# A decoder layer on eight cores: a few steps of a written-out order change places

## The chip, the cores and the metric

One Trainium2 chip; the program runs on all 8 cores, each with 4 of the 32 batch items, and no core talks to another. The metric is the device time of the slowest core in microseconds (us), as a median of runs. TensorE (PE in the profile) multiplies matrices, VectorE (DVE), ScalarE (ACT) and GpSimd (POOL) work on vectors, SyncE (SP) issues most of the DMAs. Each engine takes its instructions in the order in which they were written, and waits on semaphores.

## The reference

A pre-norm decoder layer on x of 32 x 100 x 256 (float32), with 16 heads of width 16:

```python
x = x + self_attention(layernorm(x))             # causal, rotary q and k, 100 tokens
x = x + cross_attention(layernorm(x), ctx, ctx)  # 361 context rows, biases
x = x + soft_moe(layernorm(x))                   # below
```

```python
xn, sn = rmsnorm(x) * gamma, rmsnorm(slot_embeds) * slot_gamma
logits = einsum('bnd,esd->bnes', xn, sn)          # 8 experts x 128 slots
dispatch = softmax(logits, axis=tokens); combine = softmax(logits, axis=all slots)
slots = einsum('bnd,bnes->besd', xn, dispatch)
eo = gelu(slots @ w1 + b1) @ w2 + b2              # per expert, hidden 1024
out = einsum('bmd,bnm->bnd', eo, combine)
```

## The kernel before, in words

There are two parts. `attention_and_routing` does both attentions for the core's four batch items and the first step of the routing; `experts` then runs over the eight experts, with all four items at once. A float32 value is held as a rounded part and what is left of it (hi and lo), and most products are three passes over these.

The order of the work in the first part is written out by hand. Each engine has a list of stages, (function, lag, place). `stages` (L44) goes through turns -2 to 10; in each turn it sorts the list of all parts by place, a number between 0 and 1, and calls each function for batch item turn - offset - lag, if that is 0 to 3. The offset is 0 for self attention, 4 for cross attention (CROSS), 7 for routing (ROUTE). `places` (L395 to L398) turns a string of labels into evenly spaced places: `sa` for self attention, `cx` for the context's keys and values, `xa` for cross attention, `rt` for routing. So in a turn self attention of one item, the context of the same item, or the scores of cross attention of one item and the values of the item before it, are woven into each other. An engine's own order is the only thing that the list sets; all else is set by semaphores. Equal places keep the order of the list.

What stands in the turns that matter here, with the profile's lines:

- Turns 0 to 3: self attention, and the context's keys and values. PE: `s_scores` (mx, L622 and L625), `s_scores_t` (st, L637 to L640), `s_weigh_values` (pv, L650), `s_project_out` (L550), projections (L550). SP: `place` (L481) copies q into a block form with DMAs, `place_k` (L524) the keys.
- In turns 3 to 6 the query of cross attention is made one turn ahead: `project_q` (L550), `c_transpose_q` (L738, PE), `c_round_q` (L1279, ACT), `c_leave_q` (L1053, DVE), and then eight DMAs of `c_place_q` (L503, SP) and four of `place_q_lo` (L1429, POOL). The first score of the next turn waits for all of them.
- Turns 4 to 7: `c_scores` (mx, L766) makes the scores of one head in PSUM, `c_find_max` (L1063, DVE) takes the maximum of each row: 16 of both in a turn, two PSUM banks, so score h waits for maximum h - 2. When all 16 are there, `c_transpose_max` (L748, PE), `c_make_shift` (L1069, DVE) and the DMA of `place_shift` (L508, SP) bring the maxima to where the next turn's transposed scores need them.
- Turns 5 to 8, for the item before: `c_scores_t` (st, L784, 12 units), `c_exponentiate` (L1289, ACT), `c_weigh_values` (pv, L798). Unit u of st waits for exponential u - 2. A pv is a group of matmuls with 32 columns of weights each, one per head; the trace shows eight weight loads (two per head) for it.
- Also in turns 5 to 8, once each: `transpose_slots` (L832, PE; four transposes of 128 x 128), `round_slots` (L1344, ACT), `leave_slots` (L1111, DVE).
- Also in turns 6 to 9, once each: `c_add_to_x` (L1096, DVE), which ends cross attention for an item; `route_moments` (L56 to L60 and L1121, DVE, four short instructions), `route_root` (L65 and L67, ACT, two), `normalise` (L72 to L78 and L1127, DVE, five), `transpose_xn` (L845, PE).
- At the start of turns 5, 6 and 7, `spare_products` (L555) puts four matmuls that nobody reads in front of the first score and of the first st, once 15 of the 16 maxima (11 of the 12 exponentials) of the turn before are done.
- `token_logits` (L86) and `find_max` (L93), turns 9 and 10, at the places of FILLING (L405).
- Turn -1, ACT: `round_weights` (L1184) and `round_context` (L1246); `leave_context` on POOL (L1419) and DVE (L1018) takes what is left of each half of the context.

`spare_products` changes nothing in the result. The lists themselves are in L880 to L900 (PE), L1150 to L1169 (DVE), L1375 to L1392 (ACT).

Of the kernel before, what the change touches and what calls it, by code (L numbers as in the profile page):

```python
# [16 lines left out]
B = B_ALL // CORES  # L17
# [20 lines left out]
def places(labels):  # L38

    names = labels.split()  # L40
    return {name: (n + 0.5) / len(names) for n, name in enumerate(names)}
# [54 lines left out]
def expert_rows(shared):  # L96

    kept, dispatch, dispatchT = shared
    return (kept[:, 0:B * S].rearrange("p (b s) -> p b s", b=B), dispatch[:, 0:B * S].rearrange("p (b s) -> p b s", b=B),
            dispatchT[0:S, 0:B * P].rearrange("s (b p) -> s b p", b=B))  # L100


def attention_and_routing(nc, x_dram, ctx_dram, w, consts, p, x, ident, snT_store, xnT_hi, xnT_lo, xn_tokens, first):


    with ExitStack() as ctx:
# [23 lines left out]
        slots = stage_1f.rearrange("p (e d) -> p e d", e=E)  # L130
# [7 lines left out]
        kept_logits, dispatch, dispatchT = expert_rows(first["shared"])  # L138
# [21 lines left out]
        W_QK0, W_QK1, W_SV, W_K, W_V, W_O, W_Q, W_XO, W_1 = range(1, 10)  # L160
# [47 lines left out]
        o = sb("o", [S, D])  # L208
# [33 lines left out]
        scale = norm_term[0:S, 0:B]  # L242
# [146 lines left out]
        def rotation(t, which):  # L389
# [4 lines left out]

        sa = places("v q max k back st0 o xn st1 mx0 qk st2 pv0 out mx1 pv2 pv1 st3 mx2 pv3 mx3")  # L395
        cx = places("k0 k1 v0 v1 v2")
        xa = places("pv11 mx0 max mx1 back mx2 xn mx3 o mx4 st0 mx5 st1 q mx6 st2 pv0 pv1 mx7 st3 mx8 st4 qT pv2 mx9 pv3 st5 out st6 mx10 pv5 pv4 mx11 st7 mx12 st8 pv6 pv7 slots mx13 st9 mx14 st10 pv8 st11 mx15 pv10 pv9")
        rt = places("xn _ _ dispatch _ _ _ _ moments scale _")  # L398
        STEPS = (-2, ROUTE + B + 1)
# [4 lines left out]

        FILLING = (((B - 2, xa["o"] + 0.001), (B - 2, xa["o"] + 0.003)), ((B - 2, xa["out"] + 0.002), (B - 2, 1.0)),  # L405
                   ((B - 2, xa["out"] + 0.003), (B - 1, rt["xn"] + 0.001)), ((B - 1, xa["back"] + 0.002), (B - 1, 1.0)))

# [4 lines left out]
        def of(stage, *which):  # L412
            return lambda b: stage(b, *which)
# [5 lines left out]
        def only(batch, stage, *which):  # L419

            return lambda b: stage(*which) if b == batch else None
# [124 lines left out]
        def _(pe):  # L546
# [321 lines left out]
            def token_logits(b):  # L868
# [3 lines left out]
                else:  # L872
# [8 lines left out]
                         (s_transpose_k, 0, sa["k"]), (s_transpose_back, 2, sa["back"]), (s_transpose_xn, -1, sa["xn"]),  # L881
                         (s_transpose_o, 2, sa["o"]), (project_qk, -1, sa["qk"] - 0.091), (s_project_out, 2, sa["out"] - 0.052),
                         (only(B - 3, bias_values), 2, sa["pv3"] + 0.001)]
            for t in range(NT):
# [5 lines left out]
                          (c_transpose_o, 2, xa["o"]), (c_project_out, 2, xa["out"]), (c_transpose_xn, -1, xa["xn"]),  # L890
                          (project_q, -1, xa["q"]), (c_transpose_q, -1, xa["qT"])]
            cross_part += [(of(c_scores, h), 0, xa[f"mx{h}"]) for h in range(H)]
# [3 lines left out]
            route_part = [(transpose_xn, 0, rt["xn"]), (first_logits, 0, xa["back"] + 0.001), (first_transpose, 0, xa["out"] + 0.001)]  # L896

            route_part += [(only(turn, token_logits, b), 0, place) for b, ((turn, place), _) in enumerate(FILLING)]
            pe.wait_ge(early_in[0], 2 * 16)
# [4 lines left out]
        def _(dve):  # L904
# [241 lines left out]
            def find_max(b):  # L1146
# [18 lines left out]
            cross_part += [(only(0, square_mean), -1, xa["mx15"] + 0.001), (only(0, refine_slots), 0, xa["mx2"])]  # L1165
            route_part = [(leave_xnT, 0, rt["xn"]), (route_moments, -1, rt["moments"]),
                          (normalise, -1, rt["scale"]), (first_max, 0, xa["back"] + 0.001),
                          (invert_first_sum, 0, xa["o"] + 0.002)]
            route_part += [(only(turn, find_max, b), 0, place) for b, (_, (turn, place)) in enumerate(FILLING)]  # L1169
            stages([(0, self_part), (CONTEXT, context_part), (CROSS, cross_part), (ROUTE, route_part)], *STEPS)  # L1170

        @block.scalar
        def _(act):
# [193 lines left out]
            def copy_first(b):  # L1367
                if b == 0:
# [8 lines left out]
                         (only(0, round_weights, W_SV), -1, sa["xn"]),  # L1377
                         (only(0, round_context, 0), -1, sa["xn"]), (only(0, round_weights, W_K), -1, sa["xn"]),
                         (only(0, round_weights, W_V), -1, sa["xn"]),
# [6 lines left out]
            cross_part = [(c_copy_o_raw, 2, xa["pv11"] - 0.026), (round_slots, 1, xa["slots"]), (c_round_oT, 2, xa["o"]), (only(B - 1, round_w1), 2, xa["out"] + 0.002),  # L1386
                          (c_round_xnT, -1, xa["xn"] - 0.013), (c_round_q, -1, xa["qT"]), (c_root, -2, xa["st11"] + 0.001),
                          (only(0, root_slots), -1, xa["mx15"] + 0.002), (only(0, scale_slots), 0, xa["st1"])]
            cross_part += [(only(0, square_slots, i), -1, xa[f"st{3 * i}"]) for i in range(E // 2)]
            cross_part += [(of(c_exponentiate, u), 1, xa[f"st{u}"]) for u in range(UNITS)]  # L1390
            route_part = [(round_xnT, 0, rt["xn"]), (route_root, -1, rt["moments"]), (first_exp, 0, xa["o"] + 0.001),
                          (copy_first, 0, xa["out"] + 0.001)]  # L1392
# [588 lines left out]
```

## Time and profile before

| | us |
|---|---|
| median of 3 runs | 408.57 (408.37 to 410.77) |
| the profiled execution | 409.2 |
| its span, slowest core (core 3) | 407.4 |
| spans of the 8 cores | 402.2 to 407.4 |
| PE busy | 369.7 (91% of the span) |
| DVE busy | 262.4 (64%) |
| ACT busy | 220.3 (54%) |

The span goes from the first instruction to the last one on the slowest core; 1.8 us of the profiled execution lie around it. A busy PE is not one at its peak. Where the profile tells of the granted clock, 1.00 is 2.4 GHz and 0.50 is 1.2 GHz.

### The profile page before, as it was taken

Reading aid. Unit: us, or ns where it says so; the run is one execution under the profiler, and the core shown is the slowest. Engines: PE = TensorE matmul, PEld = TensorE weight load, DVE = VectorE, ACT = ScalarE, POOL = GpSimd, SP = SyncE. Lnnn points to the kernel's source line nnn. Section 1 sums busy time; section 2 is a strip of 40 time slices with the busy share of each in tenths; the row PEclk is TensorE's granted clock in tenths of the full one; section 3 lists DMA queues with packets and bytes.
Section 4 is the critical chain, followed back from the end, with each engine's and each line's share of the span. In section 5 each row is a group of like instructions: output and inputs, shape, how many; then the busy total and the mean of one; then the engine's idle time right before and its main releaser. Section 6 shows DMA issues by size and latency. Waiting matters only on the chain.

```text
span 407.4 us, 7335 instructions; the slowest of 8 cores (402.2 to 407.4 us)
## 1 busy us (share of the span) xinstructions
PE 369.7 (91%) x2728; PEld 318.1 (78%) x2728; DVE 262.4 (64%) x513; ACT 220.3 (54%) x410; POOL 126.6 (31%) x160
## 2 busy tenths in 40 slices
PE   2677988978899898988999999999999999999995
PEld 1565877855677676657898998998989989989894
DVE  4655666477446775487668568666685686666824
ACT  4324435753344454645936828559368285593840
POOL 8934423275022200001061250610612506106430
PEclk9999999989569998999999999999999999999999
DMA  6877555332620200303221133023311330230001
GB/s 185 174 171 138 124 130 178 74 108 63 138 62 10 62 12 12 105 0 117 103 104 57 61 114 108 11 107 105 103 60 58 116 105 11 109 105 2 0 2 40
DMA packets 17980, 34.04 MB, mean 84 GB/s; under 512 B 8144, under 2 KB 12472, under 8 KB 15768
## 3 DMA queue, kind: packets, MB, share of 16 engines
q1 hardware_dynamic: 17432, 32.74, 28.2%
q0 software_dynamic: 512, 0.82, 0.8%
q8 instruction: 22, 0.36, 0.4%
q14 instruction: 14, 0.11, 0.1%
HBM read 23.63 MB, written 0.41 MB: 59 GB/s over the span
## 4 chain that ended last, share of the span: by engine, by line
PE 53%; DVE 1%; issue 1%
PE ex_p_e L1645 22%; PE ex_p_h L1630 22%; PE ex_p_c L1661 3%; PE ex_p_l L1593 2%; PE ex_p_x L1611 2%; PE ex_p_l L1611 2%; PE ex_p_l L1601 1%; DVE ex_slots_lo L1720 0%; DVE ex_y L1756 0%; PE ex_p_c L1655 0%; DVE x_all L1763 0%; DVE ex_eo L1752 0%; DVE ex_inv L1761 0%; DVE ex_eo L1766 0%; DVE w_store L1743 0%
## 5 line engine op out<-in xcount | busy, mean ns | idle before, releaser
L1630 PE MATMUL ex_p_h<-ex_slots_hi,w_store 128*128 128x512 f32 x256 | 79.7, 392 | 0.0
L1645 PE MATMUL ex_p_e<-ex_w_hi,ex_h_hi 128*128 128x256 f32 x256 | 72.5, 283 | 0.0
L1645 PE MATMUL ex_p_e<-ex_w_hi,ex_h_lo 128*128 128x256 f32 x256 | 71.9, 281 | 0.0
L1645 PE MATMUL ex_p_e<-ex_w_lo,ex_h_hi 128*128 128x256 f32 x256 | 71.9, 281 | 0.0
L1728 DVE TENSOR_TENSOR ex_h_lo<-ex_h,ex_h_hi 128x512 fp32r<-128x512 f32 x64 | 43.3, 696 | 21.6 <-ACT ex_h_hi L1837 21.6
L1836 ACT ACTIVATE ex_h<-ex_p_h,b 128x512 f32<-128x512 f32 x64 | 44.2, 691 | 19.7 <-PE ex_p_h L1630 14.3
L1630 PEld LDWEIGHTS ex_p_h<-ex_slots_hi,w_store 128*128 128x128 f32 x256 | 47.5, 188 | 9.2
L1630 PE MATMUL ex_p_h<-ex_slots_lo,w_store 128*128 128x512 f32 x128 | 49.9, 390 | 0.0
L1645 PEld LDWEIGHTS ex_p_e<-ex_w_hi,ex_h_hi 128*128 128x128 f32 x256 | 48.3, 189 | 0.3
L1645 PEld LDWEIGHTS ex_p_e<-ex_w_hi,ex_h_lo 128*128 128x128 f32 x256 | 48.3, 189 | 0.3
L1645 PEld LDWEIGHTS ex_p_e<-ex_w_lo,ex_h_hi 128*128 128x128 f32 x256 | 48.3, 189 | 0.0
L1837 ACT ACTIVATE ex_h_hi<-ex_p_h,b 128x512 fp32r<-128x512 f32 x64 | 43.6, 681 | 0.0
L1063 DVE TENSOR_REDUCE k_rot<-p_s 100x1 f32<-100x361 f32 x64 | 32.3, 525 | 13.5 <-PE p_s L766 9.2
L1867 POOL CAST ex_combine_hi<-ex_combine 128x400 fp32r<-128x400 f32 x8 | 4.1, 517 | 113.4 <-ACT ex_combine L1821 113.4
L1876 POOL CAST ex_eo_hi<-ex_eo 128x258 fp32r<-128x258 f32 x30 | 27.7, 922 | 26.7 <-DVE ex_eo L1752 26.7
L1289 ACT ACTIVATE eT<-p_e 120x400 f32<-120x400 f32 (+1 forms) x48 | 22.9, 504 | 19.8 <-PE p_e L784 19.4
L1752 DVE TENSOR_TENSOR ex_eo<-ex_p_e,b 128x256 f32<-128x256 f32 x32 | 13.6, 424 | 30.6 <-PE ex_p_e L1645 30.6
L1630 PEld LDWEIGHTS ex_p_h<-ex_slots_lo,w_store 128*128 128x128 f32 x128 | 24.0, 188 | 5.5
L1878 POOL TENSOR_TENSOR ex_eo_lo<-ex_eo,ex_eo_hi 128x258 fp32r<-128x258 f32 x30 | 24.1, 803 | 2.4
L1743 DVE TENSOR_TENSOR w_store<-w_raw,w_store 128x2048 fp32r<-128x2048 f32 x8 | 21.6, 2703 | 0.0
L1827 ACT ACTIVATE ex_slots_hi<-ex_p_x,gamma_col 128x512 fp32r<-128x512 f32 x8 | 5.5, 688 | 26.8 <-PE ex_p_x L1611 26.8
L1836 ACT ACT_TABLE_LOAD x8 | 10.3, 1283 | 17.8 <-PE ex_p_e L1645 17.8
(287 smaller groups left out, 817.4 us busy)
## 6 DMA issues: line engine op xcount, KB each, us to landing
w_raw<-in_ffn_w_dram SPq DMA_DIRECT2D x16, 1024.0 KB, 5.0
qm_hi<-c_q_hi SPq DMA_DIRECT2D x32, 50.0 KB, 2.0
shared<-in_ctx_t_dram SPq DMA_DIRECT2D x4, 362.0 KB, 5.0
k_store<-c_k_hi SPq DMA_DIRECT2D x16, 90.5 KB, 2.1
b<-in_ffn_b_dram SPq DMA_DIRECT2D x8, 128.0 KB, 3.0
w_raw<-in_ffn_slots_dram SPq DMA_DIRECT2D x1, 1024.0 KB, 6.6
qm_hi<-s_q_hi SPq DMA_DIRECT2D x16, 50.0 KB, 3.5
qm_lo<-s_q_lo SPq DMA_DIRECT2D x16, 50.0 KB, 2.5
```

The source lines that it names most:

```text
L1063: dve.tensor_reduce(c_nmax[:, h:h + 1], p_s[h % 2][0:S, 0:SC], X, ALU.max, negate=True).then_inc(c_max_ready, 1)
L1289: act.activation(eT[0:nk, u % ER].rearrange("k h q -> k (h q)"), p_e[u % 2][0:nk, 0:HP * S], ACT.Exp).then_inc(c_e_ready, 1)
L1611: mm = pe.matmul(to[:, b * P:(b + 1) * P], xn_tokens[:, b, c * P:(c + 1) * P], dispatchT[:, b, :], start=True, stop=True)
L1630: mm = pe.matmul(p_h[m % 3][:, 0:R], w[:, c, cols], a[:, c, :], start=n == 0, stop=n == 3 * DC - 1)
L1645: mm = pe.matmul(p_e[b % 2][:, 0:D], a[:, m, rows], w[:, m, :], start=m == 0 and n == 0, stop=m == HC - 1 and n == 2)
L1728: dve.tensor_tensor(h_lo[:, m, :], h[:, (HC * e + m) % 3, :], h_hi[:, m, :].bitcast(F32), ALU.subtract).then_inc(h_split, 1)
L1743: dve.tensor_tensor(first["w1_lo"][:], w1_raw[:].rearrange("p a b -> p (a b)"), first["w1_hi"][:].bitcast(F32), ALU.subtract).then_inc(w1_ ...
L1752: dve.tensor_tensor(eo[:, b, 0:D], p_e[b % 2][:, 0:D], b2[:, e % 2, :], ALU.add).then_inc(e_ready, 1)
L1836: act.activation(h[:, (HC * e + m) % 3, :], p_h[m % 3][:, 0:R], ACT.Gelu, bias=b1[:, e, m:m + 1]).then_inc(h_ready, 1)
L1837: act.activation(h_hi[:, m, :], p_h[m % 3][:, 0:R], ACT.Gelu, bias=b1[:, e, m:m + 1]).then_inc(h_ready, 1)
L1876: pool.tensor_copy(eo_hi[:, b, :], eo[:, b, :]).then_inc(eo_split, 1)
L1878: pool.tensor_tensor(eo_lo[:, b, :], eo[:, b, :], eo_hi[:, b, :].bitcast(F32), ALU.subtract).then_inc(eo_split, 1)
```

## The change

Labels change places, and some stages get another offset from their label. No instruction is added or taken away, and no wait is added. The orders of SP and of POOL come out as they were. What changes in the order of the instructions:

- PE, turns 1 to 4: the last transposed score of self attention (st3) comes ahead of pv2 and pv1 (in turn 4 score 13 of cross attention comes between these two). `s_project_out` comes two or three stages earlier (turns 2 to 5). `c_transpose_q` comes ahead of a score instead of behind it (turns 3 to 6; in turns 5 and 6 ahead of a transposed score too).
- PE, turns 5 to 8: `transpose_slots` comes between pv6 and pv7 instead of behind both; st10 comes ahead of score 14 instead of behind it.
- DVE, turns 6 to 8: `route_moments` comes right behind `c_add_to_x`, ahead of maxima 10, 11 and 12 instead of behind them; `normalise` comes ahead of `leave_slots` and maximum 13 instead of behind them.
- ACT, turns 6 to 8: `route_root` ahead of exponential 8 instead of behind it. Turns 5 and 6: `c_round_q` ahead of exponential 4 instead of behind it.
- ACT, turn -1: `round_context` of the first item behind two `round_weights` (W_K, W_V) instead of ahead of them.
- `token_logits` gets another place twice, but passes nothing on its engine by it.

```diff
-        sa = places("v q max k back st0 o xn st1 mx0 qk st2 pv0 out mx1 pv2 pv1 st3 mx2 pv3 mx3")
+        sa = places("v q max k back st0 o xn st1 mx0 qk st2 pv0 out mx1 st3 pv2 pv1 mx2 pv3 mx3")
         cx = places("k0 k1 v0 v1 v2")
-        xa = places("pv11 mx0 max mx1 back mx2 xn mx3 o mx4 st0 mx5 st1 q mx6 st2 pv0 pv1 mx7 st3 mx8 st4 qT pv2 mx9 pv3 st5 out st6 mx10 pv5 pv4 mx11 st7 mx12 st8 pv6 pv7 slots mx13 st9 mx14 st10 pv8 st11 mx15 pv10 pv9")
-        rt = places("xn _ _ dispatch _ _ _ _ moments scale _")
+        xa = places("pv11 mx0 max mx1 back mx2 xn mx3 o mx4 st0 mx5 st1 q mx6 st2 pv0 pv1 mx7 st3 mx8 st4 qT pv2 mx9 pv3 st5 out st6 mx10 pv5 pv4 mx11 st7 mx12 st8 pv6 slots pv7 mx13 st9 st10 mx14 pv8 st11 mx15 pv10 pv9")
+        rt = places("xn _ dispatch _ _ _ _ moments scale _ _")
...
-        FILLING = (((B - 2, xa["o"] + 0.001), (B - 2, xa["o"] + 0.003)), ((B - 2, xa["out"] + 0.002), (B - 2, 1.0)),
-                   ((B - 2, xa["out"] + 0.003), (B - 1, rt["xn"] + 0.001)), ((B - 1, xa["back"] + 0.002), (B - 1, 1.0)))
+        FILLING = (((B - 2, xa["o"] + 0.101), (B - 2, xa["o"] + 0.003)), ((B - 2, xa["out"] + 0.002), (B - 2, 1.0)),
+                   ((B - 2, xa["out"] + 0.103), (B - 1, rt["xn"] + 0.001)), ((B - 1, xa["back"] + 0.002), (B - 1, 1.0)))
...
-                         (s_transpose_o, 2, sa["o"]), (project_qk, -1, sa["qk"] - 0.091), (s_project_out, 2, sa["out"] - 0.052),
+                         (s_transpose_o, 2, sa["o"]), (project_qk, -1, sa["qk"] - 0.091), (s_project_out, 2, sa["out"] - 0.152),
...
-                          (project_q, -1, xa["q"]), (c_transpose_q, -1, xa["qT"])]
+                          (project_q, -1, xa["q"]), (c_transpose_q, -1, xa["qT"] - 0.052)]
...
-            route_part = [(leave_xnT, 0, rt["xn"]), (route_moments, -1, rt["moments"]),
+            route_part = [(leave_xnT, 0, rt["xn"]), (route_moments, -1, rt["moments"] - 0.1),
...
-                         (only(0, round_context, 0), -1, sa["xn"]), (only(0, round_weights, W_K), -1, sa["xn"]),
+                         (only(0, round_context, 0), -1, sa["xn"] + 0.052), (only(0, round_weights, W_K), -1, sa["xn"]),
...
-                          (c_round_xnT, -1, xa["xn"] - 0.013), (c_round_q, -1, xa["qT"]), (c_root, -2, xa["st11"] + 0.001),
+                          (c_round_xnT, -1, xa["xn"] - 0.013), (c_round_q, -1, xa["qT"] - 0.026), (c_root, -2, xa["st11"] + 0.001),
...
-            route_part = [(round_xnT, 0, rt["xn"]), (route_root, -1, rt["moments"]), (first_exp, 0, xa["o"] + 0.001),
+            route_part = [(round_xnT, 0, rt["xn"]), (route_root, -1, rt["moments"] + 0.026), (first_exp, 0, xa["o"] + 0.001),
```

## Rows read from the trace of the kernel before

**Rows 1.** Spans and granted TensorE clock of four of the eight cores.

```profile
core 1: 402.2 us, clock 0.981
...
core 3: 407.4 us, clock 0.970
...
core 5: 406.4 us, clock 0.969
core 6: 403.6 us, clock 0.989
```

**Rows 2.** The chain that ended last, core 3: start us, us, what.

```profile
189.32 10.99 PE ex_p_h L1630 x48
...
404.54 0.48 DVE x_all L1763
```

**Rows 3.** Windows of core 3: stretch, busy by engine, clock, DMA, GB/s.

```profile
103.10:120.20 17.10, 16.51 (x124) 13.45 (x124) 7.59 (x18) 6.84 (x15) 2.06 (x4) 0.50 0.44 109
120.20:123.60 3.40, 3.40 (x46) 2.43 (x38) 1.55 (x4) 1.56 (x5) 1.54 (x5) 1.00 0.00 0
```

**Rows 4.** A window of core 1; columns as in rows 3.

```profile
106.00:119.50 13.50, 12.76 (x152) 9.29 (x151) 9.21 (x24) 7.28 (x18) 4.72 (x10) 0.97 0.38 95
```

**Rows 5.** Timeline of the start: ACT, POOL, DVE, SP and the score of turn 1.

```profile
11.93 0.62 ACT L1184 CAST xw_v_hi<-w_raw 128x512 fp32r<-128x512 f32 x1 [0.64 <-DMA w_raw<-in_w_v_dram]
...
12.98 4.04 POOL L1411 TENSOR_TENSOR k_rot<-shared,t_sin 100x512 f32<-100x512 f32 x1
...
13.54 0.53 DVE L1018 TENSOR_TENSOR w_store<-shared,w_store 128x362 fp32r<-128x362 f32 x1
...
34.31 3.48 SPq L481 DMA_DIRECT2D qm_hi<-s_q_hi  x4
...
40.69 0.12 PEld L622 LDWEIGHTS p_s<-mask,ident 100*100 100x100 bf16 x1 [1.48 <-DMA qm_hi<-s_q_hi]
```

**Rows 6.** Timeline, queries of cross attention in turns 3 and 4, and who waits.

```profile
74.79 0.73 ACT L1279 ACTIVATE c_q_hi<-p_q,kinds 128x200 fp32r<-128x200 f32 x2
...
83.17 0.25 PEld L766 LDWEIGHTS p_s<-route_store,qm_hi 96*100 96x100 f32 x2 [0.96 <-DMA qm_hi<-c_q_hi]
...
98.95 0.16 PEld L766 LDWEIGHTS p_s<-k_store,qm_hi 96*100 96x100 f32 x1 [0.21 <-DMA qm_hi<-c_q_hi]
```

**Rows 7.** Timeline of PE's weight loads in turn 5, at half clock.

```profile
110.08 0.20 PEld L798 LDWEIGHTS p_o<-eT,c_v 120*32 120x32 f32 x8 [0.24 <-issue]
110.57 0.24 PEld L766 LDWEIGHTS p_s<-k_store,qm_hi 96*100 96x100 f32 x1 [0.29 <-issue]
...
116.64 0.54 PEld L798 LDWEIGHTS p_o<-eT,c_v 121*32 121x32 f32 x16 [0.18 <-ACT eT L1289]
117.46 0.72 PEld L832 LDWEIGHTS p_x<-ident,w_raw 128*128 128x128 f32 x4 [0.29 <-issue]
```

**Rows 8.** Timeline of the end of turn 6: DVE, ACT and PE's weight loads.

```profile
134.51 0.42 DVE L56 BATCH_NORM_STATS2 stats<-x_all 100x6 f32<-100x256 f32 x1
...
136.56 0.69 DVE L1111 TENSOR_TENSOR snT_lo<-p_x,snT_hi 128x512 fp32r<-128x512 f32 x1 [0.98 <-ACT snT_hi L1344]
...
138.69 0.97 DVE L1063 TENSOR_REDUCE k_rot<-p_s 100x1 f32<-100x361 f32 x2
...
135.61 0.20 ACT L65 ACTIVATE norm_term<-var 100x1 f32<-100x1 f32 x1 [0.89 <-DVE var L1121]
...
136.42 0.90 ACT L1289 ACTIVATE eT<-p_e 121x400 f32<-121x400 f32 x2
...
138.08 0.50 PEld L798 LDWEIGHTS p_o<-eT,c_v 120*32 120x32 f32 x24 [0.18 <-ACT eT L1289]
139.27 0.77 PEld L555 LDWEIGHTS p_s<-snT_hi 128*128 128x128 f32 x4 [0.69 <-DVE k_rot L1063]
```

**Rows 9.** Timeline of the ends of turns 7 and 8: DVE and ACT.

```profile
157.68 0.35 DVE L1069 TENSOR_TENSOR t_sin<-p_x,kinds 16x200 fp32r<-16x200 f32 x1
...
168.42 0.59 ACT L1344 CAST snT_hi<-p_x 128x512 fp32r<-128x512 f32 x1 [0.34 <-PE p_x L832]
```

## The prediction, made before the change was run

> **What bounds the kernel now.** I read the list of cores first, then the chain of waits, then windows over the attention part, and last the timeline engine by engine around each moved stage. The cores differ by 5.2 us although they do the same work [rows 1], so the slowest core is made by something else than the program. The chain shows the second part as unbroken PE work: the expert layers start at about 189.3 and the last instruction stands at 404.5 [rows 2]; nothing in the change reaches into it. So the question is by how much the first part ends earlier on the slowest core.
>
> The windows show what separates the cores. Core 3 ran at a granted clock of 0.50 from 103.1 to 120.2, with PE busy for 16.5 of 17.1 us [rows 3]; core 1 did more (152 matmul records in 13.5 us against 124 in 17.1) in about the same place at 0.97 [rows 4]. That stretch is turn 5. It separates core 3 from core 6 by 3.8 us and from core 1 by 5.2 [rows 1].
>
> **The change, part by part.** I count in the profiled execution, 409.2 (span 407.4 and 1.8 around it). It lies 0.63 above the median of 408.57, so the sum of the changes is taken off the median at the end. Where the parts say "turn", I mean that of the written order.
>
> *Turn -1.* The context is rounded behind W_K and W_V. Both of these wait for their DMA anyway (the second starts at 11.93 after 0.64 of idle time), so they don't start earlier. The context's two pieces (0.45 each) follow at 12.55 and end near 13.4; DVE takes its half at 13.54, so it just does not wait. POOL takes its half about 1 us later and pushes k_rot from 12.98 to about 14. None of this can show, since the first score of turn 1 waits 1.48 at 40.69 for copies of q that SP issues from 34.31 on [rows 5]; SP works through a queue of DMAs there whose order is unchanged. Cost 0. Without that cover, DVE's part beside POOL's could lose up to 0.5.
>
> *Turns 0 to 4.* Moved here are `s_project_out`, st3 and `c_transpose_q`. All gains meet the same door: the first score of cross attention at 83.17 waits 0.96 for the DMAs of the query, and these follow c_q_hi, which ACT rounds at 74.79 [rows 6]. ACT does that without idle time ahead of it, behind work whose place is unchanged, so an earlier transpose is not used. Turn 4 ends at the same door: the first score of turn 5 waits at 98.95 for DMAs of the second query [rows 6]. st3, now earlier, lets the last maximum of turn 4 end up to 0.5 earlier, but the transpose of the maxima stands behind that score. Cost 0; bounds -0.2 (the wait of 0.21) and +0.2.
>
> *Turn 5, slots between pv6 and pv7.* Two pv in one group take 0.82 at half clock (116.64 to 117.46), one alone takes 0.49 (110.08 to 110.57) with 0.24 of idle time ahead of it [rows 7]. Split, they take 0.49 + 0.24 + 0.49 - 0.82 = 0.40 more of an engine that is busy through. The clock rises at 120.2 whatever was done by then, and the work that is left over then runs at twice the speed, so half of it stays: +0.2, bounds 0 and +0.4. The other moves of the turn only trade places within a full PE: 0.
>
> The idle times of rows 7 can be read as waits for exponentials or as the price of going from one tile form to another. The Trainium skill, in "TensorEngine Tiling (Array Packing)", section "Key Properties", says that changing the tiling mode drains TensorE. By that rule the split adds a change into and out of 32-column tiles in every one of turns 5 to 8, and it speaks against this move; with 0.40 in turn 5 and no cover anywhere the sum would be about 1 us worse. By the other reading the split is free.
>
> *Turn 6, moments, `normalise`, `route_root`.* Before [rows 8]: DVE runs the moments at 134.51 to 135.57; ACT has waited 0.89 for them and only then (135.61) does the roots, rounds the slots and comes to exponential 9 at 136.42; DVE idles 0.98 until `leave_slots` at 136.56 (0.69), then maximum 13, then `normalise` for about 1.1, then maxima 14 and 15 at 138.69 (0.97). PE's spare products for turn 7 wait 0.69 for maximum 14 and start at 139.27. After: the moments (1.06) run right behind `c_add_to_x`, so maxima 10 to 12 end 1.06 minus 0.2 later than before, near 135.45; score 12 waits about 0.85 for maximum 10, and so do st8 and pv6 to pv7 behind it. `normalise` then fills DVE's idle stretch (135.45 to 136.6). ACT no longer waits for the moments, but exponential 8 and the slots come that 0.85 later: exponential 8 at about 135.15, slots rounded 135.7 to 136.3, exponential 9 at 136.45. That is where it was. `leave_slots` and maximum 13 stay too (136.6, 137.2), but maxima 14 and 15 follow at once: 14 ends near 138.15, 1.0 earlier. PE's last three pv (from 138.08, 0.50, and the tail of the matmuls) then set the spare products, near 138.7 instead of 139.27: -0.55. The next turn begins with them, so that is kept. Bounds: -1.0 (all that DVE gains) and +0.3 (the stall at score 12 is passed on in part). I take the middle, as both neighbours of it are rows.
>
> *Turn 7.* The same on DVE, but there is no score in turn 8 that waits for the maxima. What opens turn 8 is `c_make_shift` at 157.68 [rows 9] and the DMA behind it, and that stands on DVE behind `leave_xnT`, which waits for ACT, which waits for exponential 11 and the last pv; these stay. I take -0.1; bounds -0.9 and +0.3. The earlier `c_transpose_q` of turns 5 and 6 ends in DMAs that have the rest of the turn to land: 0.
>
> *Turn 8.* No scores, so no stall at score 12. PE waits between pv6 and pv7 for exponential 7, and the slots' transposes fill that: they end 0.42 earlier. ACT idled 0.34 ahead of rounding the slots at 168.42 [rows 9]; with the roots ahead of exponential 8 it goes through to exponential 9 and 11 some 0.25 earlier, and turn 9 starts by that: -0.25, bounds -0.6 and 0.
>
> Sum: 0 + 0 + 0.2 - 0.55 - 0.1 - 0.25 = -0.7. From 409.2 that gives 408.5, from the median **407.9 us**. The bounds add up to -2.7 (405.9) and +1.7 with the start's 0.5 (410.3).
>
> **The rivals.**
>
> *The half clock in turn 5 goes away on every core.* Then the slowest core is like core 6, 403.6 [rows 1], if core 5's later loss does not come back: 403.6 + 1.8 - 0.9 (turns 6 to 8) - 0.63 = 403.9. For it: core 1 kept 0.97 there with the same program [rows 4], and the end of turns 6 and 7 gets less idle PE time. Against it: what PE does up to 110 in turn 5 is all but unchanged, and one core of eight is enough to keep the time.
>
> *The half clock in turn 5 lasts longer.* The clock rose at 120.2 just behind the unsplit pv and slots [rows 3, 7]; now there are two more breaks of 0.2 to 0.3 in that place. If the next 3.4 us (120.20 to 123.60) run at half as well, that costs 3.4 x 5.2 / 17.1 = 1.0, at most 1.7 where PE never waits: 408.9 to 409.6. The Trainium skill, in "TensorE: Matmul & The Clock Gate", section "Part 4: PE-mode transpose", says that a transpose does not count as PE-busy in the same way as a matmul. By that rule the slots' transposes do nothing for the clock and only the breaks count, so it speaks for this rival; no row here can tell it from the other reading, as the clock rose with them ahead of it.
>
> *Slower, by the moments.* Place: maximum 10 in turns 6 and 7, which now stands behind four instructions of `route_moments`. Price: the 0.85 that score 12 waits, twice, if exponential 9 comes later by it. It decides from the point where the chain moments, maximum 10, score 12, st8, slots, rounding reaches exponential 9 later than 136.42: my estimate leaves it no slack at all. Then 408.57 + 0.2 + 1.7 - 0.25 = 410.2. Against it: the old chain of moments, roots and rounding went away for it, and that one ended in the same place.
>
> That the change does nothing, as half of its moves pass nothing that waits, is inside the forecast.
>
> **How the numbers follow.** Forecast 0.62, half clock gone 0.13, half clock longer 0.15, slower by the moments 0.10. The forecast's own range is 406.5 to 409.3. The range of all has to take in the two slower cases, 410.2, and most of the first: 403.9 to 410.3. A measurement of this kernel tells about 1%, 4.1 us, from no change. Below 404.5 lies only the first rival: 0.13. Above 412.7 lies half of the last one, where its stalls lay core 5's later loss (406.4 against 403.6 of core 6, 2.8) on top: 0.05. The rest is 0.82.
>
> **What would show it.** Right: waits at 83.17 and 98.95 as before; in turn 6 DVE's idle time ahead of `leave_slots` gone, a new wait of some 0.85 at score 12, spare products no longer waiting for DVE; the first matmul of the experts some 0.5 to 1 us earlier on each core with the same clock; some core at 0.50 through most of turn 5. Wrong: no core with a long stretch at 0.50 (first rival), a stretch that ends past 120 plus 3 (second), exponential 9 later against the turn's start (third).

## The result, and the profile after

The changed kernel took 414.8 us (median; 412.3 to 416.6) against 408.57 before: a ratio of 1.0136, 95% interval 1.0071 to 1.0201. Measured again beside other executions of the kernel before, it was 1.0057 (1.0004 to 1.0110). Both intervals lie above 1, so it is slower; 407.9 had been forecast. The ratios leave out executions in which one die was disturbed, and those over 1.5% above the quickest of the same kernel, so they flatter a kernel whose time scatters: of ten executions a_ctx_back and a_st10_back, in the table further down, keep five and b_slots six. The profiled execution took 414.31, its slowest core's span is 412.5.

The list of cores of the changed kernel, which answers to [rows 1]: the slowest is 5.1 us above the slowest of before, the quickest only 0.7 above the quickest.

```profile
core 1: 412.5 us, clock 0.957
core 2: 402.9 us, clock 0.987
...
core 7: 409.5 us, clock 0.971
```

The slowest cores of the two kernels, core 3 before and core 1 after, can be laid side by side by a few instructions of PE:

| stretch | before, core 3 | after, core 1 | difference |
|---|---|---|---|
| to the first score of turn 0 | 24.5 | 25.7 | +1.2 |
| from there to the first score of turn 5 | 74.5 | 74.2 | -0.3 |
| turn 5 | 23.7 | 25.9 | +2.2 |
| turn 6 | 17.6 | 17.4 | -0.2 |
| turn 7, between the transposes of the maxima | 16.7 | 15.9 | -0.8 |
| turn 8 and on, to the experts' first product (L1611) | 26.9 | 29.8 | +2.9 |

The rest, 223 us, is the same on every core. As a mean over the eight cores the first score of turn 0 goes from 23.7 to 25.7; core by core the start is 1.2 to 3.5 late, 2.0 in the mean. Turns 6 and 7 gain. Turns 5 and 8 of the slowest core lose, and in both the clock is at its lower level (0.50, 1.2 GHz). The windows of the changed kernel's core 1, columns as in [rows 3]:

```profile
103.90:121.00 17.10, 16.23 (x116) 12.88 (x116) 7.84 (x19) 6.07 (x14) 2.06 (x4) 0.50 0.45 110
121.00:127.80 6.80, 6.80 (x49) 4.92 (x49) 2.35 (x6) 2.01 (x6) 2.67 (x6) 0.50 0.00 0
127.80:131.20 3.40, 3.13 (x18) 2.20 (x17) 2.76 (x9) 1.03 (x3) 0.00 (x0) 1.00 0.22 30
```

The half clock starts in the same place as in [rows 3], but lasts 23.9 us instead of 17.1, with PE full in the last 6.8 of them. In turn 8 it falls again for 6.8 us (165.3 to 172.2).

The start on core 3, in the timeline; it answers to [rows 5]:

```profile
12.48 0.62 ACT L1184 CAST w_store<-w_raw 128x512 fp32r<-128x512 f32 x1 [1.61 <-DMA w_raw<-in_w_k_dram]
...
13.95 0.88 ACT L1246 CAST w_store<-shared 128x362 fp32r<-128x362 f32 x2
...
15.43 1.57 POOL L1411 TENSOR_TENSOR k_rot<-shared,t_sin 100x512 f32<-100x512 f32 x1
...
12.17 0.69 DVE L946 TENSOR_TENSOR q_rot<-shared,t_sin 100x512 f32<-100x512 f32 x1
14.87 0.99 DVE L1018 TENSOR_TENSOR w_store<-shared,w_store 128x362 fp32r<-128x362 f32 x1 [2.00 <-ACT w_store L1246]
15.78 1.76 DVE L915 TENSOR_TENSOR snT_lo<-w_raw,snT_hi 128x512 fp32r<-128x512 f32 x1
...
17.66 0.24 PEld L550 LDWEIGHTS p_q<-snT_hi,s_xnT_hi 128*100 128x100 f32 x1 [7.69 <-issue]
...
37.67 2.93 SPq L481 DMA_DIRECT2D qm_hi<-s_q_hi  x4
...
42.85 0.12 PEld L622 LDWEIGHTS p_s<-mask,ident 100*100 100x100 bf16 x1 [2.15 <-DMA qm_hi<-s_q_hi]
```

DVE now idles 2.00 us in front of its half of the context, takes 0.99 for it (0.53 before), and only then comes to the remainder of W_SV (L915), for which PE's first projection of v waits. Lines of the kernel before on this core that were not shown, the last of them for turn 5:

```profile
10.67 0.62 ACT L1184 CAST w_store<-w_raw 128x512 fp32r<-128x512 f32 x1 [0.23 <-DMA w_raw<-in_w_k_dram]
...
13.99 0.68 DVE L915 TENSOR_TENSOR snT_lo<-w_raw,snT_hi 128x512 fp32r<-128x512 f32 x1
...
14.79 0.24 PEld L550 LDWEIGHTS p_q<-snT_hi,s_xnT_hi 128*100 128x100 f32 x1 [4.06 <-issue]
...
103.69 0.48 PEld L784 LDWEIGHTS p_e<-qm_hi,route_store 112*121 112x121 f32 x2 [1.79 <-DMA qm_hi<-t_sin]
```

The projection starts 2.9 later. The queue that was to cover this is no cover: SP issues the copies of q for turn 1 at 37.67 instead of 34.31, as it waits itself for what PE makes, and the wait at the first score of turn 1 grew from 1.48 to 2.15.

The end of turn 6 on core 2, where the clock is whole; it answers to [rows 8]:

```profile
129.68 0.43 DVE L56 BATCH_NORM_STATS2 stats<-x_all 100x6 f32<-100x256 f32 x1
...
132.91 0.41 DVE L1127 TENSOR_SCALAR xn_tokens<-x_all,mv,norm_term 100x256 f32<-100x256 f32 x1
133.41 0.69 DVE L1111 TENSOR_TENSOR snT_lo<-p_x,snT_hi 128x512 fp32r<-128x512 f32 x1
134.02 1.55 DVE L1063 TENSOR_REDUCE k_rot<-p_s 100x1 f32<-100x361 f32 x3
...
131.25 0.16 PEld L766 LDWEIGHTS p_s<-k_store,qm_hi 96*100 96x100 f32 x1 [0.86 <-DVE k_rot L1063]
...
135.59 0.77 PEld L555 LDWEIGHTS p_s<-snT_hi 128*128 128x128 f32 x4 [0.15 <-DVE k_rot L1063]
```

These signs came as the prediction has them: `normalise` fills DVE's 0.98 of idle time ahead of `leave_slots`, score 12 waits 0.86 (forecast 0.85), and the spare products wait 0.15 for the maximum instead of 0.69. What did not come is that exponential 9 stays "where it was": on the cores with a whole clock it starts 14.22 after the turn's first score instead of 13.75, which is the sign that the prediction gave for its third rival. The turn ends earlier all the same.

### The profile page after: what moved, and what is told of

Its sections match the earlier page's. It is cut to its first block, busy times and chain, and to the rows that moved or that the text cites. A ratio compares the mean times of both kernels' runs of the same rounds, so it can differ in the third digit from the quotient of the medians.

```text
span 412.5 us, 7335 instructions; the slowest of 8 cores (402.9 to 412.5 us)
## 1 busy us (share of the span) xinstructions
PE 374.8 (91%) x2728; PEld 319.9 (78%) x2728; DVE 264.6 (64%) x513; ACT 220.8 (54%) x410; POOL 124.0 (30%) x160
## 4 chain that ended last, share of the span: by engine, by line
PE 52%; DVE 1%; issue 1%
PE ex_p_e L1645 22%; PE ex_p_h L1630 21%; PE ex_p_c L1661 3%; PE ex_p_l L1593 2%; PE ex_p_x L1611 2%; PE ex_p_l L1611 2%; PE ex_p_l L1601 1%; DVE ex_slots_lo L1720 0%; DVE ex_y L1756 0%; PE ex_p_c L1655 0%; DVE x_all L1763 0%; DVE ex_eo L1752 0%; DVE ex_inv L1761 0%; DVE ex_eo L1766 0%; DVE w_store L1743 0%
## 5 line engine op out<-in xcount | busy, mean ns | idle before, releaser
L1063 DVE TENSOR_REDUCE k_rot<-p_s 100x1 f32<-100x361 f32 x64 | 32.7, 526 | 17.4 <-PE p_s L766 10.3
L1878 POOL TENSOR_TENSOR ex_eo_lo<-ex_eo,ex_eo_hi 128x258 fp32r<-128x258 f32 x30 | 24.1, 802 | 2.4
```

The source lines that it names most:

```text
L1063: dve.tensor_reduce(c_nmax[:, h:h + 1], p_s[h % 2][0:S, 0:SC], X, ALU.max, negate=True).then_inc(c_max_ready, 1)
L1878: pool.tensor_tensor(eo_lo[:, b, :], eo[:, b, :], eo_hi[:, b, :].bitcast(F32), ALU.subtract).then_inc(eo_split, 1)
```

## The experiments

A name with a_ is the changed kernel with an edit, one with b_ the kernel before with an edit. "First score" is that of turn 0, a mean over eight cores of one profiled execution. "Half clock" is the longest stretch at 0.50 that begins in turn 5, of the eight cores of that execution.

| kernel | ratio to before (95%) | first score, us | half clock, us |
|---|---|---|---|
| before | 1 | 23.7 | 17.1 |
| changed; again | 1.0136; 1.0057 | 25.7; 25.5 | 23.9; 20.5 |
| a_ctx_back | 0.9996 (0.9957 to 1.0035) | 24.0 | 23.9 |
| b_ctx | 1.0062 (1.0017 to 1.0107) | 25.6 | 17.1 |
| a_slots_back | 1.0052 (1.0028 to 1.0077) | 25.7 | 3.4 |
| a_both_back | 0.9981 (0.9963 to 1.0000) | 24.3 | 3.4 |
| b_slots | 1.0036 (1.0008 to 1.0065) | 24.5 | 20.5 |
| b_mom | 0.9987 (0.9961 to 1.0013) | 24.1 | 17.1 |
| a_wsv_first | 1.0171 (1.0141 to 1.0201) | 25.1 | 23.9 |
| b_mom_wsv | 1.0012 (0.9995 to 1.0029) | 25.1 | 17.1 |
| a_slots_first | 1.0074 (1.0042 to 1.0106) | 25.7 | 3.4 |
| a_score_split | 1.0056 (1.0014 to 1.0097) | 25.5 | 23.9 |
| a_st10_back | 1.0018 (0.9970 to 1.0065) | 25.5 | 3.4 |
| b_slots_first | 1.0016 (0.9987 to 1.0046) | 23.8 | 6.8 |
| b_score_split | 1.0052 (1.0020 to 1.0085) | 23.8 | 13.7 |
| a_fill | 1.0007 (0.9987 to 1.0026) | 25.7 | 0 |
| both_fill | 0.9974 (0.9951 to 0.9997) | 24.1 | 0 |
| both_fill_more | 0.9927 (0.9905 to 0.9948) | 23.8 | 3.4 |
| split_fill_more | 0.9903 (0.9883 to 0.9923) | 23.7 | 0 |

### The late start

**a_ctx_back** and **b_ctx**: the context's rounding put back, and moved alone.

```diff
-  (only(0, round_context, 0), -1, sa["xn"] + 0.052)   # a_ctx_back goes from this line to the next, b_ctx the other way
+  (only(0, round_context, 0), -1, sa["xn"])
```

> The changed kernel with the context's rounding put back ahead of W_K and W_V. Theory START (moving the context made the first score of turn 0 come 2 us later on every core, mean 25.7 against 23.7, and nothing later gives it back): the first score comes back to a mean of about 23.7, the first cross score to about 82.2, and the cores' mean span falls from 407.1 by about 2.2 to 404.9 or, with the gain of turns 6 to 8, near 404. The time falls by at least 2.2 to 412.6 or below. Theory CLOCK (the time comes from half-clock stretches that the split of the slots makes longer in turn 5): the start may come back, but the slowest core keeps a stretch at 0.50 that is longer than 17.1 us, and the time stays at 412 to 415.

> The kernel before with the context's rounding moved behind W_K and W_V and nothing else. Theory START: first score of turn 0 at a mean of 25.7 in place of 23.7, first cross score some 2.2 later than 82.2, the cores' mean span some 2 above 404.9, time about 410.6. Theory of the prediction (the move is covered): first score of turn 0 within 0.5 of 23.7, time unchanged at 408.6.

The first score comes back to 24.0, and it goes to 25.6 when this stage alone is moved: the 2 us are the context's and nobody else's. (Kernels with the context in its old place lie between 23.7 and 24.5, those with it moved and W_SV in its old place between 25.5 and 25.7.) By itself the move costs 1.0062. In a_ctx_back the cores' mean span fell to 404.1, as START has it, but the slowest core of that execution stood at 0.50 for 23.9 us (span 411.1), as CLOCK has it, and the median of all its ten executions is 411.8, against 409.0 for the kernel before beside it. So the start alone does not bring the time back. Both theories hold, each for its part.

**a_wsv_first** takes W_SV's remainder out from behind the wait. **b_mom_wsv** does the same beside the moments' move, in the kernel before.

```diff
-  (only(0, leave_weights, W_SV), -1, sa["qk"] + 0.0015), (only(0, leave_context, 0), -1, sa["qk"] + 0.001),
+  (only(0, leave_weights, W_SV), -1, sa["qk"] + 0.0005), (only(0, leave_context, 0), -1, sa["qk"] + 0.001),
```

> The changed kernel with one more move: on DVE the remainder of W_SV (L915) comes ahead of the context's half (L1018) that now has to wait. Theory WAIT (the start is late since W_SV's remainder is queued on DVE behind the wait for the context's rounding): the remainder ends near 13.5, s_project_v starts near 13.6 in place of 16.55 and the first score of turn 0 comes 1.4 to 1.9 earlier, at a mean of 23.8 to 24.3. Theory BESIDE (the start is late since DVE's instructions run at half their pace beside POOL's k_rot, whichever they are): s_project_v starts earlier, but the remainders of W_K and W_V then take 1.0 to 1.8 each in place of 0.68, the moments behind them stay near 17.5 and the first score of turn 0 comes at a mean of 25 or later.

> The kernel before with three moves: moments, normalisation and roots as in the change; the context's rounding behind W_K and W_V as in the change; and W_SV's remainder ahead of the context's half on DVE. Theory WAIT: first score of turn 0 at 23.7 or below, cores' mean span 403.9 or below, time 408 or below (0.996 to 0.999 of the kernel before). Theory BESIDE: first score at 25 or later, cores' mean span 405 or above, time 409.5 or above.

The timeline of a_wsv_first, core 1, DVE, POOL and PE's loads:

```profile
12.93 0.69 DVE L915 TENSOR_TENSOR snT_lo<-w_raw,snT_hi 128x512 fp32r<-128x512 f32 x1
14.47 1.00 DVE L1018 TENSOR_TENSOR w_store<-shared,w_store 128x362 fp32r<-128x362 f32 x1 [0.85 <-ACT w_store L1246]
15.40 1.76 DVE L915 TENSOR_TENSOR w_store<-w_raw,w_store 128x512 fp32r<-128x512 f32 x1
...
17.69 0.41 DVE L56 BATCH_NORM_STATS2 stats<-x_all 100x6 f32<-100x256 f32 x1
...
15.04 1.57 POOL L1411 TENSOR_TENSOR k_rot<-shared,t_sin 100x512 f32<-100x512 f32 x1
...
13.73 0.24 PEld L550 LDWEIGHTS p_q<-snT_hi,s_xnT_hi 128*100 128x100 f32 x1 [3.62 <-issue]
17.28 1.71 PEld L550 LDWEIGHTS p_s<-w_store 128*128 128x128 f32 x6 [1.59 <-issue]
```

BESIDE is right in the end. The projection of v does start at 13.73, but now the remainder of W_K takes the 1.76 beside k_rot, PE waits for it at 17.28, and the moments behind stand at 17.69. The first score gains 0.6 of the 2.0, and in b_mom_wsv it is at 25.1 too.

### The half clock in turn 5

**a_slots_back**, **a_both_back** and **b_slots**: the slots' transposes put back behind both pv, the same with the context put back too, and the slots alone moved.

```diff
-  st8 pv6 slots pv7 mx13      # as in the change, and in b_slots
+  st8 pv6 pv7 slots mx13      # a_slots_back, a_both_back
```

> The changed kernel with the slots' transposes put back behind pv6 and pv7. Theory CLOCK: no core stays at 0.50 for more than 17.1 us from about 104 on, and the time falls by 2 us or more although the start stays late (first score of turn 0 at a mean of 25.7). Theory START: start late as in the changed kernel, the cores' mean span stays within 0.5 of 407.1, the time changes only by which core has a half-clock stretch, between 411 and 416.

> The changed kernel with both put back: the context's rounding ahead of W_K and W_V, and the slots' transposes behind pv6 and pv7. If these two are the whole loss (theory START plus CLOCK): first score of turn 0 at a mean of about 23.8, no core at 0.50 for more than 17.1 us from about 104 on, cores' mean span about 404, time 407.5 to 409, a ratio to the kernel before of 0.996 to 1.000 with a narrow spread of the runs. If something else of the change costs too (the moves in turns 1 to 6): cores' mean span stays above 405 and the time above 409.5.

> The kernel before with only the slots' transposes moved between pv6 and pv7. Theory CLOCK: some core of most executions has a stretch at 0.50 of 20 us or more from about 103 on and a span of 410 or more, and the time goes up to 411 to 414 although the start is as before (23.7). The forecast (the split costs 0 to 0.4): cores' mean span within 0.5 of 404.9, no core above 409 in most runs, time 408.6 to 409.

With both put back the loss is gone: 0.9981. a_slots_back has no stretch over 3.4 us in turn 5, and a median of 410.3 although its start stays late, as CLOCK has it. b_slots loses with the start in its old order (the median of all ten is 411.3, against 408.8), and its windows on core 0 show how, the lower clock with PE full past the end of the turn:

```profile
106.70:120.40 13.70, 13.70 (x111) 10.24 (x110) 7.43 (x18) 5.65 (x13) 2.06 (x4) 0.50 0.45 109
120.40:123.80 3.40, 3.40 (x37) 2.37 (x33) 0.63 (x2) 1.72 (x5) 1.05 (x5) 0.50 0.00 0
123.80:127.20 3.40, 3.40 (x14) 2.73 (x12) 1.69 (x5) 0.00 (x1) 1.63 (x2) 0.50 0.00 0
```

One profiled execution shows a long stretch on at most three cores of eight, and often on none, so the stretches have to be counted over kernels. With pv6 and pv7 together and the slots behind them (before, b_ctx, b_mom, b_mom_wsv, a_slots_back, a_both_back: 48 cores) there are eight stretches over 7 us, of 10.2 to 17.1. With the slots between (changed twice, a_ctx_back, b_slots, a_wsv_first, a_st10_back: 48 cores) there are six, of 20.5 to 23.9. They are no more frequent, but longer. In the first group they end ahead of the spare products of turn 6, in the second only behind them.

**a_slots_first**, **a_score_split**, **a_st10_back**, and the changed kernel again (**after_again**, no edit), then the first two on the kernel before (**b_slots_first**, **b_score_split**; the order on the other engines is kept, but for DVE's maximum 13, which goes with its score):

```diff
   st8 slots pv6 pv7 mx13      # *_slots_first: the pair whole, the transposes ahead of it
   st8 pv6 mx13 pv7 slots      # *_score_split: the pair broken by score 13, the transposes behind
   st9 mx14 st10               # a_st10_back: st10 behind score 14 again
```

> The changed kernel itself once more, for more executions of it beside the kernel before and beside the next three kernels. Expected by theory CLOCK: in most executions at least one core with a span of 410 or more and a mean clock of 0.966 or less; time 412 to 416.

> The changed kernel with the slots' transposes ahead of pv6 and pv7 in place of between them; the order on the other engines is that of the changed kernel. Theory SPLIT (the half clock lasts longer because pv6 and pv7 stand alone and PE has two more breaks): as with the slots behind both, no stretch at 0.50 over 17.1 us in turn 5, time about 410.3. Theory PLACE (it lasts longer because the slots' transposes come earlier than behind both pv): stretches of 20 us or more in turn 5 remain and the time is 412 to 416.

> The changed kernel with score 13 between pv6 and pv7 and the slots' transposes behind both. Theory SPLIT: pv6 and pv7 stand alone as in the changed kernel, stretches at 0.50 of 20 us or more in turn 5 and a time of 412 to 416. Theory PLACE: no stretch over 17.1 us in turn 5, time about 410.3.

> The changed kernel with st10 behind score 14 again; the slots stay between pv6 and pv7. In the kernel before with only the slots moved the longest stretch seen was 20.5 us, in the changed kernel 23.9. If st10 ahead of score 14 makes the difference (theory ST10): longest stretch in turn 5 is 20.5, time 411.5 to 413.5. If the slots' place alone makes both (theory SPLIT or PLACE): stretches of 23.9 and times of 412 to 416 remain.

> The kernel before with only the slots' transposes moved ahead of pv6 and pv7, which stay together; the order on the other engines is as before. Theory SPLIT (breaking the pair is what lengthens the half clock): as the kernel before, stretches at 0.50 in turn 5 of 17.1 us at most, ratio 0.998 to 1.002. Theory PLACE (the earlier transposes are): stretches of 20 us or more, spans of 409 and above on some core in most executions, ratio 1.003 to 1.008 as with the slots between the pair.

> The kernel before with only score 13 moved between pv6 and pv7, the slots' transposes stay behind pv7. Theory SPLIT: stretches of 20 us or more at 0.50 in turn 5, spans of 409 and above on some core in most executions, ratio 1.003 to 1.008. Theory PLACE: as the kernel before, 17.1 at most, ratio 0.998 to 1.002.

These did not settle what it is in the split. On the kernel before, breaking the pair by a score costs 1.0052 and the earlier transposes 1.0016, which speaks for SPLIT; but b_score_split's longest stretch is 13.7, not 20, and on the changed kernel it is the whole pair that has the larger ratio, 1.0074, with no stretch over 3.4 in its profiled execution. The spans of all executions, which are on record for every core, say a little more for the kernel before: above 408.5 us lie 14 of 80 cores of b_score_split, 4 of 80 of b_slots_first, and none of 80 of b_mom, which has the pair and the slots as before. So there it is the break in the pair that makes the long cores, in the main; on the changed kernel the two are not told apart. In the profiled execution of a_st10_back no long stretch occurred, but in two others a core has a span of 415.5 and of 416.0, as long as in the changed kernel (up to 414.8 in its first four), so st10 alone is not what makes them.

**a_fill** and **both_fill**: six products that nobody reads in PE's idle time at the start of turn 5, in the changed kernel and in a_both_back.

```diff
+                if u == 0 and not b:
+                    pe.wait_ge(s_e_ready, NT * B)
+                    spare_products(p_e[0], 6)
                 if u == 0 and b:
```

> The changed kernel with six more products that nobody reads, in front of the first transposed score of turn 5, where PE waits about 1.6 us for the shifts' DMA. Theory GAP (that wait sets the half clock of turn 5 off): no core has a stretch at 0.50 over 3.4 us between 100 and 130, the slowest core is at 406 or below, time 407 or below, in spite of the split and of the late start. If the gap is not what sets it off: long stretches as in the changed kernel, time 412 to 416.

> The same six products in the changed kernel with the context's rounding and the slots put back. Theory GAP: no stretch over 3.4 us at 0.50 between 100 and 130, cores' spans of 401 to 405, time 404 to 406, a ratio of 0.988 to 0.993. If the gap is not what sets it off: 408 to 409 as without the products, or more.

The six products and the first transposed score (L787 here, L784 without the added lines), which now waits 0.69 for its DMA instead of some 1.8, in the timeline of both_fill, core 2:

```profile
102.87 1.23 PEld L555 LDWEIGHTS p_e<-snT_hi 128*128 128x128 f32 x6
104.79 0.29 PEld L787 LDWEIGHTS p_e<-qm_hi,route_store 112*121 112x121 f32 x2 [0.69 <-DMA qm_hi<-t_sin]
```

And the window of turn 5 of a_fill, core 1, with the split and the late start in it:

```profile
103.00:120.00 17.00, 15.96 (x174) 11.85 (x174) 10.95 (x27) 7.91 (x20) 4.38 (x10) 1.00 0.51 121
```

The clock did not fall in turn 5 on any of the 16 cores of the two, where 82 of the 96 of the first two groups had at least 3.4 us at 0.50. That is GAP. That the products must stand in the idle time is not shown apart: no kernel has six more of them at another place of the turn. Its times were too hopeful: a_fill came to 1.0007 (409.8 us) and not to 407, both_fill to 0.9974 and not to 0.988 to 0.993, since shorter falls remained at 119 to 128 and 156 to 167 on some cores.

**both_fill_more** and **split_fill_more**: four more products at each of the two gaps left, and the split again on top.

```diff
-                    spare_products(p_s[0], 4)
+                    spare_products(p_s[0], 8 if b == 2 else 4)
...
-                    spare_products(p_e[0], 4)
+                    spare_products(p_e[0], 8 if b == 3 else 4)
```

> The kernel with the six products (context's rounding and slots put back), and four more products that nobody reads at the start of turn 6, ahead of the first score, and at the start of turn 8, ahead of the first transposed score, where PE was idle for 0.9 to 1.8 us behind the four that stand there. Theory GAP: stretches at 0.50 between 118 and 128 and between 155 and 170 go away on nearly all cores, spans of 401 to 404, time 404 to 406.5, ratio 0.987 to 0.994. If these two falls have another cause: time 408 to 409 as with the six products alone, or longer by up to 0.9 per place where the products are in the way.

> The kernel both_fill_more with the slots' transposes between pv6 and pv7 again, as in the change. If the split loses only by way of the half clock: no long stretch here either, and the time is that of both_fill_more within 1.0, perhaps lower, as the quickest cores of the kernels with the split were 1 us quicker than those without it. If the split loses by itself (by the breaks between forms of tiles): 1 us or more above both_fill_more on every core.

GAP holds for these two places as well: on 16 cores four falls of 3.4 us are left there (and one in turn 5). And split_fill_more, whose cores are listed here, is the quickest of all: a ratio of 0.9903, 404.9 us.

```profile
core 0: 401.7 us, clock 0.995
core 1: 402.5 us, clock 0.991
core 2: 401.8 us, clock 0.981
core 3: 400.0 us, clock 0.995
core 4: 401.9 us, clock 0.988
core 5: 400.7 us, clock 0.988
core 6: 402.8 us, clock 0.985
core 7: 401.2 us, clock 0.988
```

### The moments alone

**b_mom** (`token_logits` gets its other place too, as in the change):

```diff
-        rt = places("xn _ _ dispatch _ _ _ _ moments scale _")
+        rt = places("xn _ dispatch _ _ _ _ moments scale _ _")
...
-  (route_moments, -1, rt["moments"]) ... (route_root, -1, rt["moments"])
+  (route_moments, -1, rt["moments"] - 0.1) ... (route_root, -1, rt["moments"] + 0.026)
```

> The kernel before with only the moments, the normalisation and the roots moved (turns 6 to 8). If the forecast's terms for turns 6 to 8 hold, turn 6 on a core at full clock takes some 0.5 less than 17.7, turns 7 and 8 together some 0.4 less, the start is as before (23.7), and the time is about 407.7. If the stall at score 12 is passed on (the rival), turns 6 and 7 take 0.85 more each and the time is about 410.

On cores whose clock stayed whole through the turn, the means are:

| us | before | b_mom | changed | a_both_back |
|---|---|---|---|---|
| turn 6 | 17.63 | 17.46 | 17.20 | 17.35 |
| turn 7 | 16.68 | 16.06 | 15.88 | 16.05 |
| turn 8 | 26.66 | 27.24 | 27.00 | 27.24 |

The moments gain 0.2 and 0.6 in turns 6 and 7 and hand 0.6 back in turn 8: the transpose of the maxima comes earlier, but `c_make_shift` behind it on DVE does not, and so neither does the DMA. From the transpose that begins turn 7 to the first transposed score of turn 8 it takes 20.3 in both kernels. So they are worth 0.2, and the ratio of 0.9987 is no change that could be told. Of the third rival the stall at score 12 occurs (0.94 in turn 6) and exponential 9 comes 0.36 later, but the turn does not end later by it.

## Why the prediction was wrong

*Turn -1, "cost 0".* This is the step that failed first, by 2.0 us in the mean over the cores. Its cover was a wait further down [rows 5], and a wait is a cover only if its releaser does not move with the loss: SP issues the copies of q behind ACT's rounding of them, and went from 34.31 to 37.67. The price was bounded by DVE's half alone (0.5), without what is queued behind it: the remainder of W_SV, at 1.76 instead of 0.68, for which PE stands idle. It was also taken for granted that the context would be ready near 13.4: now that it stands behind W_K and W_V, it is as late as their data, and on core 3 ACT got W_K's at 12.48 instead of 10.67, with the same DMAs ahead of them. On core 1, where they came at 11.62, DVE still idled for 1.04.

Beside POOL's k_rot, DVE's instructions take 0.99 and 1.76 here, and k_rot 1.57; before, k_rot took 4.04 [rows 5] and DVE its usual 0.53 and 0.68. The move changed which of the two has to wait. The Trainium skill, "SBUF — State Buffer", section "SBUF: two separate sides", says that a DVE instruction with two inputs in SBUF and one of GpSimd that reads SBUF exclude each other, and that the one that starts first keeps the port to its end. The rows agree: the 1.76 of W_SV's remainder begin at 15.78 beside k_rot, which ends at 17.00, and end 0.54 later.

*Turns 0 to 4, "cost 0".* Right within what can be told: from the first score of turn 0 to that of turn 4 it takes 58.5 before and 58.7 after, as means over the cores, and to that of turn 5 75.0 and 75.6, where kernels with the order of before in these turns (b_mom, b_slots, b_slots_first, b_score_split) take 75.0 to 75.6 too. Both doors held: the first score of turn 4 waits 0.96 still, and that of turn 5 waits 0.55 instead of 0.31, as the work ahead of it is done earlier.

*Turn 5, "+0.2".* Wrong on the core with the long half clock. There the second rival came, whose sign, "a stretch that ends past 120 plus 3", is in the windows. It was given 0.15, and priced as one more piece of 3.4 us, 1.0 to 1.7; it was two pieces, +2.2 in turn 5 of the slowest core, and a second stretch in turn 8 added 2.9, which the prediction had only as "core 5's later loss" (2.8), on top of its third rival and at 0.05. That the time is the slowest of eight cores is what makes a stretch on one core count in full: the mean span rose by 2.2 (404.9 to 407.1), the slowest by 5.1.

Where the clock stays whole, the split is a gain: split_fill_more against both_fill_more, on cores at 1.00, takes 17.20 against 17.40 in turn 6, 15.88 against 16.06 in turn 7 and 26.97 against 27.23 in turn 8, 0.6 together, with single cores within 0.15 of these means. Turn 5 has 18.70 against 18.98, but single cores differ there by up to 1.2, and a_fill with the split has 18.94 against 18.89 of both_fill without: the prediction's +0.2 can't be told. The rule in the Trainium skill, "TensorEngine Tiling (Array Packing)", section "Key Properties", by which the split would have been about 1 us worse through the changes of tile form, does not show as a loss here: the sign of turns 6 to 8 is the other one.

*Turns 6 to 8, "-0.55, -0.1, -0.25".* Measured on cores at full clock: -0.43, -0.80, +0.34. The bounds between turns 7 and 8 lie ahead of the door that the prediction names there, the first transposed score of turn 8. Counted from that door the terms are -0.43, -0.2 and -0.25, -0.9 together as forecast. The term of turn 8 is right, size and place: from the door to the experts' first product it takes 22.8 instead of 23.0, in b_slots too, and 23.0 in b_mom, so the slots' transposes make it and not the roots. The term of turn 6 has the wrong cause. The moments, to which it was put down, are worth 0.17 there alone (b_mom), and the split alone is worth nothing in turns 6 and 7 (17.69 and 16.69 in b_slots). With the other moves, the split left out, turn 6 gains 0.28 (a_both_back); the split on top brings the last 0.15, by way of DVE: `leave_slots` starts 13.98 after the turn's first score instead of 14.13, and the last score of the turn no longer waits for a maximum. The score in a_both_back, core 3, and in the changed kernel, core 2:

```profile
134.45 0.16 PEld L766 LDWEIGHTS p_s<-k_store,qm_hi 96*100 96x100 f32 x1 [0.48 <-DVE k_rot L1063]
...
134.60 0.16 PEld L766 LDWEIGHTS p_s<-k_store,qm_hi 96*100 96x100 f32 x1
```

In b_mom and in b_slots that wait is 0.47 to 0.48 as well. That the sum of the three was met is in part luck: 0.57 of the 0.89 is the split's (changed against a_both_back), of which the prediction had the 0.25 of turn 8, and in turn 5 it had entered the split as a cost.

*What stays open.* Why the clock stays at 1.2 GHz for 20 us and more after the split, although PE is busy for 23.0 of the 23.9 us (core 1 of the changed kernel), is not shown. That the gap ahead of the first transposed score goes with the fall is shown by a_fill, both_fill and the two that fill more: one fall in turn 5 on 32 cores. The gap does not tell which core stays low for long: it is 1.75 to 1.89 us on every core of before and of the changed kernel (1.79 at 103.69 on core 3, shown above), and what differs between those cores is not known; the prediction had looked only at where the clock rises. The Trainium skill, "TensorE: Matmul & The Clock Gate", section "HAM oscillation — how this bites in real kernels", warns of waits for DMAs between bursts of matmuls; its example has waits of about 3 to 5 us, so the rows agree in kind only: here 1.75 to 1.89 went ahead of the falls, and with the gap filled the long stretches were gone.

## What to carry to other kernels

A wait that is to cover a loss must be followed to what releases it; if that comes from the engine that is late, there is no cover. Price a moved stage by everything queued behind it on each engine that waits for it, at the durations it will have beside its new neighbours. Where the slowest of several cores is the metric and the clock differs between them, look first for the idle time ahead of each fall of the clock: filling it was worth more here (1.0136 or 1.0057 to 1.0007) than all moves of the change, and it turned the split from a loss into a gain.

## What was not expected of the hardware

A remainder of 128 x 512 on DVE takes 0.68 us, or 1.76 beside a GpSimd addition; the addition takes 1.57, or 4.04 when DVE's instructions go ahead of it. PE can be full for 20.5 us out of 20.5 at the lower clock (b_slots, core 0) and not be granted the higher one, while on four other cores (2, 3, 6 and 7) the same instructions get it back after 3.4.
